# Graph attention with residual norms: one tile per slot for the closing work of the last layer, and two residual buffers

### What is the reference?

```python
q = (x @ Wq.T).reshape(b, n, 12, 32)
k = (x @ Wk.T).reshape(b, n, 12, 32)
v = (x @ Wv.T + bv).reshape(b, n, 12, 32)
bias = (adj + adj)[:, None]
scores = einsum('bqhd,bkhd->bhqk', q, k) * 384 ** -0.5 + bias
row_nonzero = any(scores != 0, axis=-1, keepdims=True)
scores = where(row_nonzero, scores, -inf)
p = nan_to_num(softmax(scores))
out = einsum('bhqk,bkhd->bqhd', p, v).reshape(b, n, h)
y = layernorm(x + out @ Wo.T + bo)
...
```

### What was edited?

In both attention layers y has two buffers with a load semaphore each, the residual of the next batch element but one is loaded once a result is stored, and the bias is added in early slots of the same batch element (before: slot 7 of 8, slot 11 of 12). In the last layer the four normalising operations on GpSimd, formerly all in slot 7, take slots 7, 8, 9 and 10; the four adjacency sums on ScalarE, formerly all in slot 7, take slots 3 to 6. ScalarE evicts the transposes 0 and 1 before the slot's exponentials, and VectorE computes both pairs of inverse row sums before it turns to the context and the fillers. The z tiles take two matmuls per token tile with 8 columns where three with 4 were, and VectorE adds the parts. Some x, v and z fillers change slots.

```diff
-            sp.dma_start(y[:], x_t[0]).then_inc(y_loaded, 16)
+            for b in range(2):
+                sp.dma_start(y[b][:], x_t[b]).then_inc(y_loaded[b], 16)
...
-                    sp.dma_start(out_t[i - 1], y[:]).then_inc(y_stored, 16)
+                    sp.dma_start(out_t[i - 1], y[1 - par][:]).then_inc(y_stored, 16)
+                if not first and not last:
                     sp.wait_ge(y_stored, i * 16)
-                    sp.dma_start(y[:], x_t[i]).then_inc(y_loaded, 16)
+                    sp.dma_start(y[1 - par][:], x_t[i + 1]).then_inc(y_loaded[1 - par], 16)
...
+            def finish(b, t):
+                tile = y[b % 2][:, t]
...
+                    pool.tensor_scalar(out=tile, in0=tile, scalar1=mean_var[:, t, 0:1],
+                                       scalar2=rstd[:, t:t + 1], op0=ALU.subtract, op1=ALU.mult).then_inc(y_ready, 1)
...
-                    if s == L.stats["finish"] and not first:
-                        finish(i - 1)
-                    if s == L.stats["bias"]:
-                        add_bias(i)
+                    if not first:
+                        for t in L.stats["finish"].get(s, ()):
+                            finish(i - 1, t)
+                    for t in L.stats["bias"].get(s, ()):
+                        add_bias(i, t)
...
+            def adj_sums(b, t):
                 act.wait_ge(adj_loaded, b * 16 + 16)
-                if not isinstance(b, int) or b > 0:
-                    act.wait_ge(z_done, b * NT)
-                for t in range(QT):
-                    ge(act, adj_summed, b * QT + t)
-                    act.activation(adj_junk[:], adj_sb[par][:, t], ACT.Copy, scale=-1.0,
-                                   accum_out=adj_nsum[:, t:t + 1]).then_inc(adj_summed, 1)
+                ge(act, z_done, (b - 1) * NT)
+                ge(act, adj_summed, b * QT + t)
+                act.activation(adj_junk[:], adj_sb[b % 2][:, t], ACT.Copy, scale=-1.0,
+                               accum_out=adj_nsum[:, b % 2, t:t + 1]).then_inc(adj_summed, 1)
...
                     if old and L.between:
                         transposed_out(b, n, 0)
+                        transposed_out(b, n, 1)
                     if s < NU:
                         exp_of(i, s, 0)
...
-                    if old:
+                    if old and not L.between:
                         transposed_out(b, n, 1)
...
-                dve.tensor_tensor(out=sum_nonzero[:, g], in0=bank[:, 0:QT * G].rearrange("p (t h) -> p t h", t=QT),
-                                  in1=adj_nsum[:].unsqueeze(2).broadcast_to([P, QT, G]),
-                                  op=ALU.not_equal).then_inc(z_done, 1)
+                sums = bank[:, 0:2 * QT * G].rearrange("p (t two h) -> p t two h", t=QT, two=2)
+                ge(dve, z_done, b * NT + g)
+                dve.tensor_tensor(out=k_part[:], in0=sums[:, :, 1], in1=adj_nsum[:, b % 2].unsqueeze(2).broadcast_to([P, QT, G]),
+                                  op=ALU.subtract).then_inc(z_part, 1)
+                dve.wait_ge(z_part, b * NT + (g + 1))
+                dve.scalar_tensor_tensor(out=sum_nonzero[:, g], in0=sums[:, :, 0], scalar=-1.0, in1=k_part[:],
+                                         op0=ALU.mult, op1=ALU.not_equal).then_inc(z_done, 1)
...
                     if L.between and s < NU:
                         inverses(i, s, 0)
+                        inverses(i, s, 1)
                     for before, m in products(i, s):
                         ctx_out(i - 1 if before else i, m, bank(("pv", m, s)))
                     for task in fill[:mid]:
                         filler(*task, s)
...
-                    if L.between and s < NU:
-                        inverses(i, s, 1)
...
-                    pe.matmul(bank[:, t * G:(t + 1) * G], q_t[:, g, toks], k_sums[:, g, 0], start=True, stop=False)
-                    pe.matmul(bank[:, t * G:(t + 1) * G], q_t[:, g, toks], k_sums[:, g, 1], start=False, stop=False)
-                    last = pe.matmul(bank[:, t * G:(t + 1) * G], q_l[:, g, toks], k_sums[:, g, 0], start=False, stop=True)
+                    cols = slice(t * 2 * G, (t + 1) * 2 * G)
+                    pe.matmul(bank[:, cols], q_t[:, g, toks], k_sums[:, g], start=True, stop=False)
+                    last = pe.matmul(bank[:, cols], q_l[:, g, toks], k_sums[:, g], start=False, stop=True)
...
-FIRST_STATS = {"squares": {2: (0, 1), 3: (2, 3)}, "finish_parts": {3: ("spread",), 5: (0, 1)}, "pow": 4, "finish": 6,
-               "bias": 7, "tail": {1: (0, 1), 2: (2, 3)}, "finish_order": ("spread", 0, 1)}
-LAST_FILL = {0: [("q", 2), ("o", 0)], 1: [("o", 1)], 2: [("k", 2), ("o", 2)], 3: [("x", 0), ("x", 1)],
-             4: [("o", 3), ("x", 2), ("z", 2)], 5: [("q", 0)], 6: [("k", 0), ("v", 0)], 7: [("v", 1)],
-             8: [("q", 1), ("z", 0)], 9: [("k", 1)], 10: [("v", 2)], 11: [("v", 3), ("z", 1)]}
-LAST_STATS = {"adj": 7, "finish_parts": {3: (0,), 5: (1,), 6: ("spread",)}, "pow": 6, "finish": 7, "bias": 11,
+FIRST_STATS = {"squares": {2: (0, 1), 3: (2, 3)}, "finish_parts": {3: ("spread",), 5: (0, 1)}, "pow": 4,
+               "finish": {6: (0, 1), 7: (2, 3)}, "bias": {2: (0, 1), 3: (2, 3)},
+               "tail": {1: (0, 1), 2: (2, 3)}, "finish_order": ("spread", 0, 1)}
+LAST_FILL = {0: [("q", 2), ("o", 0)], 1: [("o", 1)], 2: [("k", 2), ("o", 2)], 3: [("z", 2), ("x", 0)],
+             4: [("o", 3), ("x", 1), ("x", 2)], 5: [("q", 0)], 6: [("k", 0), ("v", 0)], 7: [("v", 1)],
+             8: [("q", 1), ("z", 0)], 9: [("k", 1)], 10: [("v", 2), ("v", 3)], 11: [("z", 1)]}
+LAST_STATS = {"adj": {3: 0, 4: 1, 5: 2, 6: 3}, "finish_parts": {3: (0,), 5: (1,), 6: ("spread",)}, "pow": 6,
+              "finish": {7: (0,), 8: (1,), 9: (2,), 10: (3,)}, "bias": {1: (0, 1), 2: (2, 3)},
```

More of the change, by code:

```diff
@@ L97, in attention_layer @@
         adj_sb = [sb(f"adj{b}", [P, QT, N]) for b in range(2)]
-        x_in, y = sb("x_in", [P, QT, D]), sb("y", [P, QT, D])
+        x_in = sb("x_in", [P, QT, D])
+        y = [sb(f"y{b}", [P, QT, D]) for b in range(2)]
         at_h, at_l = sb("at_h", [P, M3, N], F32R), sb("at_l", [P, M3, N], F32R)
@@ L117, in attention_layer @@
             k_sums = sb("k_sums", [P, NT, 2, G], F32R)
-            adj_nsum, sum_nonzero = sb("adj_nsum", [P, QT]), sb("sum_nonzero", [P, NT, QT, G])
+            adj_nsum, sum_nonzero = sb("adj_nsum", [P, 2, QT]), sb("sum_nonzero", [P, NT, QT, G])
+            k_part = sb("k_part", [P, QT, G])
             adj_junk = sb("adj_junk", [P, N])
@@ L124, in attention_layer @@
             sem(n) for n in ("first_in", "const_in", "consts_set", "w_hi", "w_lo"))
-        x_loaded, adj_loaded, y_loaded, y_stored = (sem(n) for n in ("x_loaded", "adj_loaded", "y_loaded", "y_stored"))
+        x_loaded, adj_loaded, y_stored = (sem(n) for n in ("x_loaded", "adj_loaded", "y_stored"))
+        y_loaded = [sem(f"y{b}_loaded") for b in range(2)]
         x_full, xt_hi, xt_lo = sem("x_full"), sem("xt_hi"), sem("xt_lo")
         qk_full, qk_hi, qk_done, v_full, v_done = (sem(n) for n in ("qk_full", "qk_hi", "qk_done", "v_full", "v_done"))
-        k_sum_hi = sem("k_sum_hi")
+        k_sum_hi, z_part = sem("k_sum_hi"), sem("z_part")
         k_masked, z_full, z_done, adj_summed = sem("k_masked"), sem("z_full"), sem("z_done"), sem("adj_summed")
@@ L142, in attention_layer @@
                "wk": staged(pt[:].rearrange("p a b c d -> p (a b c d)"), 2048, M3, W),
-               "wo": staged(probs[:].rearrange("p a b -> p (a b)"), 0, NT, D), "wv": y[:, 0:M3]}
+               "wo": staged(probs[:].rearrange("p a b -> p (a b)"), 0, NT, D), "wv": y[0][:, 0:M3]}
         halves = [("wq", wq_h, wq_l), ("wk", wk_h, wk_l), ("wv", wv_h, wv_l), ("wo", wo_h, wo_l)]
@@ L233, in batch @@
                     sp.wait_ge(y_ready, i * QT)
-                    sp.dma_start(out_t[i - 1], y[:]).then_inc(y_stored, 16)
+                    sp.dma_start(out_t[i - 1], y[1 - par][:]).then_inc(y_stored, 16)
+                if not first and not last:
                     sp.wait_ge(y_stored, i * 16)
-                    sp.dma_start(y[:], x_t[i]).then_inc(y_loaded, 16)
+                    sp.dma_start(y[1 - par][:], x_t[i + 1]).then_inc(y_loaded[1 - par], 16)
             loops(batch)
             sp.wait_ge(y_ready, B * QT)
-            sp.dma_start(out_t[B - 1], y[:]).then_inc(y_stored, 16)
+            sp.dma_start(out_t[B - 1], y[(B - 1) % 2][:]).then_inc(y_stored, 16)
             sp.wait_ge(y_stored, B * 16)
@@ L280, in pow_of @@
                 pool.tensor_tensor(out=rstd[:], in0=spread[:], in1=minus_half[:], op=ALU.pow).then_inc(rstd_ready, 1)
-            def finish(b):
+            def finish(b, t):
+                tile = y[b % 2][:, t]
                 if L.rms:
-                    for t in range(QT):
-                        pool.wait_ge(y_scaled, b * QT + (t + 1))
-                        pool.tensor_tensor(out=y[:, t], in0=y[:, t], in1=ga_row[:], op=ALU.add).then_inc(y_ready, 1)
```

(41 more changed lines are left out.)

### What did one profiled run look like?

How to read it: one execution, slowest core, us unless ns; L and a number is a source line. 1 busy time by engine, 2 the same in 40 slices (tenths; PEclk the granted TensorE clock), 3 DMA queues, 4 the chain that set the end, 5 groups by cost and what they waited for, 6 DMA issues and landing times. The chain is left out here.

```text
span 3590.9 us, 71298 instructions
## 1 busy us (share of the span) xinstructions
PE 3363.5 (94%) x23776; PEld 2690.5 (75%) x23776; DVE 2145.5 (60%) x5898; ACT 2174.5 (61%) x5133; POOL 1417.7 (39%) x1818
## 2 busy tenths in 40 slices
PE   7999999999999969999999995999999999999996
PEld 5777777777777658888888884777777777777774
DVE  4655656655556535555555554666666666666665
ACT  4666665666666534444444444777777777777775
POOL 2344334443334410110110112555656555565555
PEclk9999999999999989999999997999999999999998
DMA  3011111121111121111111113011111111111100
GB/s 99 13 59 57 39 39 39 48 68 39 39 39 39 36 104 53 62 52 61 64 50 61 65 41 108 13 40 40 40 40 40 48 57 40 40 51 40 40 19 28
DMA packets 103285, 175.09 MB, mean 49 GB/s; under 512 B 4288, under 2 KB 83392, under 8 KB 102976
## 3 DMA queue, kind: packets, MB, share of 16 engines
q1 hardware_dynamic: 102976, 171.21, 13.9%
HBM read 120.86 MB, written 37.75 MB: 44 GB/s over the span
## 5 line engine op out<-in xcount | busy, mean ns | idle before, releaser
L361 ACT ACTIVATE a_probs<-a_neg_s,a_neg_max 128x512 f32<-128x512 f32 x1280 | 911.6, 716 | 267.5 <-DVE a_neg_max L499 267.5
L499 DVE CUSTOM_DVE_ANT_0 a_neg_s<-a_sc,a_adj 128x512 f32<-128x512 f32 x1280 | 805.9, 685 | 58.3 <-PE a_sc L719 43.6
L370 ACT ACTIVATE a_pt<-a_tp 128x512 f32<-128x512 f32 x960 | 564.3, 588 | 420.1 <-PE a_tp L731 419.8
L731 PE MATMUL a_tp<-a_ident,a_probs 128*128 128x128 f32 x5120 | 726.7, 284 | 89.7 <-ACT a_pt L370 72.7
L731 PEld LDWEIGHTS a_tp<-a_ident,a_probs 128*128 128x128 f32 x5120 | 579.8, 144 | 304.5 <-issue 214.7
L274 POOL TENSOR_SCALAR a_probs<-a_probs,a_row_inv,a_row_keep 128x512 f32<-128x512 f32 x768 | 583.1, 769 | 549.7 <-DVE a_row_inv L512 549.7
L274 POOL TENSOR_SCALAR a_probs<-a_probs,a_row_inv 128x512 f32<-128x512 f32 x512 | 354.2, 711 | 704.1 <-DVE a_row_inv L512 704.1
L743 PE MATMUL a_rb<-a_pt,a_v 128*32 128x256 f32 (+1 forms) x5120 | 452.4, 399 | 2.5 <-ACT a_pt L370 1.5
L924 ACT ACTIVATE ff_tanh<-ff_ring,ff_b_half 128x512 f32<-128x512 f32 x192 | 132.2, 689 | 412.3 <-PE ff_ring L1069 412.2
L526 DVE TENSOR_TENSOR a_ct_l<-a_rb,a_ct_h 128x256 fp32r<-128x256 f32 x224 | 95.2, 425 | 464.2 <-ACT a_ct_h L377 464.2
L743 PEld LDWEIGHTS a_rb<-a_pt,a_v 128*32 128x32 f32 (+1 forms) x5120 | 231.1, 124 | 181.7 <-issue 70.8
(11 more groups left out here) (120 smaller groups left out, 6637.4 us busy)
## 6 DMA issues: line engine op xcount, KB each, us to landing
a_adj<-in_adj_dram SPq DMA_DIRECT2D x32, 1024.0 KB, 8.2
a_x_in<-in_x_dram SPq DMA_DIRECT2D x16, 768.0 KB, 6.3
a_y<-in_x_dram SPq DMA_DIRECT2D x16, 768.0 KB, 4.6
attended_dram<-a_y SPq DMA_DIRECT2D x16, 768.0 KB, 3.5
ff_a_in<-attended_dram SPq DMA_DIRECT2D x16, 768.0 KB, 4.6
ff_a_res<-ff_a_in SPq DMA_DIRECT2D x16, 768.0 KB, 3.5
ff_x_res<-in_x_dram SPq DMA_DIRECT2D x16, 768.0 KB, 4.5
layer_dram<-ff_y SPq DMA_DIRECT2D x16, 768.0 KB, 3.6
```

What stands on the lines that cost most here:

```text
L361: act.activation(probs[:, (4 * n + k) % PR], neg_s[:, (4 * n + k) % NR], ACT.Exp, scale=-1.0, bias=neg_max[:, n % 2, k:k + 1], accum_out=r ...
L370: act.activation(pt[:, m % 2, j, :, (t % 2) * P:(t % 2 + 1) * P], tp[:, k % 2].rearrange("p (c q) -> p c q", c=QT), ACT.Copy).then_inc(ev_ ...
L499: dve.tensor_tensor_reduce(out=neg_s[:, (4 * n + k) % NR], in0=sc[:, k], in1=adj_sb[par][:, t], scale=-L.adj_factor, scalar=3.0e38, op0=AL ...
L731: last = pe.transpose(tp[:, k % 2, c * P:(c + 1) * P], probs[:, (4 * n + k) % PR, c * P:(c + 1) * P], ident[:])
```

### How long did it take before?

| what | value |
|---|---|
| median of 3 executions | 3590.14 us (3586.99 to 3592.87) |
| the profiled execution's own time | 3592.69 us |
| its span | 3590.9 us |
| PE busy | 3363.5 us (94%) |
| ACT busy | 2174.5 us (61%) |
| DVE busy | 2145.5 us (60%) |
| POOL busy | 1417.7 us (39%) |
| granted TensorE clock, whole span | 0.971 |
| granted TensorE clock, 2520 to 2800 us (last layer) | 0.96 |

### What did the forecast say?

TensorE was taken to limit the last layer, busy all 6.40 us of an ordinary slot. 3.9 + 2.5 + 1.3 = 7.7 us per batch element, less 1.2, gives 6.5; in 15 elements 98 us: 3492 us, range 3450 to 3550.

### Did it help?

The kernel now needs 2.8% less time.

| | before | changed |
|---|---|---|
| median | 3589.68 us (3586.99 to 3592.87) | 3488.97 us (3484.72 to 3491.17) |
| ratio | | 0.972 (95% interval 0.9705 to 0.9734) |
| PE busy / span | 3363.5 / 3590.9 us | 3299.6 / 3487.4 us |
| granted clock, whole span | 0.971 | 0.984 |

The account below looks back on a forecast made before the run.

Parts of the forecast that it names:

- Step 1: Last layer: normalising operations dealt out one per slot fit GpSimd's idle time; stall and clock loss go, 3.9 us per batch element.
- The two slots of 6.75 us: Last layer: length expected for the two slots at the normalising block, which took 9.0 and 8.4 us before.
- Step 2: Last layer: evicting transpose 1 before two exponentials removes TensorE's wait; 2.5 of 3.8 us per batch element counted.
- The loop that the forecast named as the way to a slower kernel: Exponential 0 waits for transpose 1; a loop 0.7 us over a slot loses 8 us per batch element, 3600 us; slower 0.05.
- Step 3: Last layer: three z matmuls of four columns take 0.33 us; twelve fewer save 1.3 us per batch element.
- The deduction of 1.2 us for new waits: Last layer: taken off for waits showing once TensorE is faster: denser VectorE slots, three fillers in slot 4.
- the first layer would not move: First layer: stays as it is within a few us.
- the second buffer and the earlier bias take nothing off: Second buffer for y and earlier bias: claimed to take nothing off the chain.

### Why was the prediction right, and where its steps were not?

The forecast was 3492 us in a range of 3450 to 3550 us; the changed kernel takes 3488.97 us where the one before takes 3589.68. The sum is right to 3 us. Its steps are less so.

**The main cause.** In the last layer TensorE sets the pace, and it was made to stand by work that other engines did in blocks; such a stand could cost the clock of the matmuls behind it too. With all parts in, a batch element takes 78.57 us instead of 85.45: 2.4 us less idle time of TensorE, 1.3 us for twelve z matmuls fewer, and 3.2 us because the granted clock rose from 0.96 to 1.00. Over the last layer the time at the lower clock level fell from 126 to 32 us. No single part does this. Dealing the four normalising operations out is the largest if one asks what is lost without it (62.7 us, hardly apart from the 58.3 us of the new order of fillers), but put alone on top of the kernel before (with two residual buffers) it gives 16.7 us, less than the order of fillers alone (27.0 us). The largest wait before, for ScalarE's evictions (45.4 of 67.0 us in 1000 us), has no such run by itself, so what it is worth alone stays open.

**Step 1, the block of normalising operations and the clock behind it: 3.9 us per batch element.** The size fits the finished kernel: with the block put back it takes 3551.67 us, 62.7 us or 4.2 per element, about half of it the wait and half the clock. The step that failed is its reasoning: "Dealt out one per slot, an operation of 1.6 us fits into the idle time of GpSimd, so I expect stall and clock loss to go". It fits, and the stall behind GpSimd goes, but dealt out alone it leaves the clock at 0.80 in slot 9 behind another wait, 0.99 us in slot 8 for ScalarE's eviction, and slot 5 loses the clock more often than before. (The two slots of 6.75 us against which the step counts have no row behind them; they came to 13.1 us in the changed kernel.)

In the kernel before, GpSimd's block cost TensorE only about 0.8 us of waiting (9.8 us in 12 times); in the finished kernel with the block put back it costs 2.55 us. The difference is mostly that TensorE came late to the wait before: slot 8 took 7.06 us, not 5.68. Of these 1.4 us, 0.76 are the wait for an eviction, 0.45 the z matmuls (slot 8 grows so when they are put back) and 0.2 the adjacency sums (put back together with the normalisation they lengthen slot 8 by that, and the wait for GpSimd stays at 2.3 us). That wait for an eviction in slot 8 comes from the adjacency sums and the old eviction order together: with either put back without the other, slot 8 has none. Waits that overlap hide each other, so taking one away gives less than putting it back costs. That a step is on the chain of waits doesn't say that taking it off gives back its length.

**The clock.** With the block put back but TensorE given matmuls without use through the 2.55 us, the granted clock of the slot stayed at 1.00 in all of the batch elements 3 to 15, where it had fallen in all of them, and the time was 13.3 us shorter; so the wait brings the clock down there. The stores and loads of that time don't: the changed kernel keeps 1.00 in this slot with 260 GB/s beside it. It then fell in slot 4 instead, behind a wait of 0.90 us that the changed kernel has too. The changed kernel lost it there once, in its second batch element, and kept it in the thirteen after. Here the Trainium skill (TensorE: Matmul & The Clock Gate, What's actually happening) says that the window in which activity is watched is free-running and isn't reset when a kernel starts, so that the moment at which the clock changes depends on where the work lands in it; the runs agree in that the same slot keeps or loses the clock in different kernels and in batch elements of one, but none of them varies that alone. What decides it stays open.

**Step 2, transpose 1 evicted ahead of the exponentials: 2.5 us of 3.8.** Right in size: with the old order alone the kernel takes 3526.49 us, 37.5 us more or 2.5 per element. Not all of it is the wait that the forecast counted. TensorE's waits for ScalarE are 30.5 us in 1000 us instead of none, but those for VectorE are shorter, so all its waits together grow by some 1.4 us per element; another 11 us of the 37.5 are the clock, with 54 us at the lower level instead of 32. The loop that the forecast named as the way to a slower kernel doesn't close: ScalarE's idle time ahead of evictions is 24.1 us in two batch elements, where it was 34.6.

**Step 3, twelve z matmuls fewer: 1.3 us.** Mis-sized. Put back they cost 7.7 us, 0.5 per element, of which the difference between the sets of runs can be 4.6 us; by the traces a batch element takes 78.8 us with them and 78.6 without. The matmuls are 0.11 us each, but in slot 3 they stand just ahead of x transposes that wait for VectorE (0.5 us with more z matmuls, 0.9 us with fewer), and slot 9 is 0.44 us shorter with them.

**What the sum left out.** The deduction of 1.2 us for new waits was of the right kind and too small: TensorE waits 1.8 us for the attended sum of o 3 in slot 4 and 0.3 us for VectorE's eviction in slot 9. The fillers aren't the reason for the first, since it stays with their old order. The new order of fillers isn't in the sum as a gain at all, yet with the old one the kernel takes 3547.24 us, 58.3 more: slots 10 and 11 take 13.5 us instead of 11.6, since slot 10 starved TensorE and slot 11 overfilled it, and slot 5 takes about 8.5 us instead of 6.9, since the clock falls there. So it is partly luck that the total came out within 3 us: a gain that was left out stood in for steps that alone give less than was counted.

**The rest.** That the first layer would not move holds (0.9 us at its last store). That the second buffer and the earlier bias take nothing off holds: alone they make the kernel 0.26% slower (3601.40 us against 3594.62). The traces show 0.25 us more in slot 8, some 4 us in all, and 132 us at the lower clock level instead of 126, some 3 us; why isn't known.

### What carries over to other kernels?

Where one engine sets the pace and several others hold it up at the same place, weigh them together: measure each part both alone and taken out of the finished kernel, because waits that overlap make the first number small (16.7 us here) and the second large (62.7 us), and neither can be added up. Look for gains in slots with too little work for the limiting engine too, as they turn into a wait in the slot after. Count what a wait costs in the clock of the matmuls behind it, and expect a cured place to move the loss elsewhere.

### What did the runs show of the hardware?

VectorE's small operation on the row flags, two columns wide, which comes just ahead of each reciprocal of the row sums, has a median of 161 ns in the changed kernel but a mean of 320 and a maximum of 647; before, the mean was 184. Of the 384 in the changed kernel 146 take over 250 ns, and 145 of these fall under GpSimd's scaling and end within 60 ns of the end of one of its operations; before, 47 took as long. Timeline of the changed kernel:

```profile
2720.06 1.52 POOL L279 TENSOR_SCALAR a_probs<-a_probs,a_row_inv,a_row_keep 128x512 f32<-128x512 f32 x2 [3.68 <-DVE a_row_inv L523]
...
2721.00 0.59 DVE L520 SCALAR_TENSOR_TENSOR a_row_keep<-a_neg_max,a_sum_nonzero 128x2 f32<-128x2 f32 x1 [1.17 <-ACT a_probs L365]
```

It ends at 2721.59 us, just as GpSimd ends at 2721.58. The Trainium skill (SBUF — State Buffer, SBUF: two separate sides) describes a pair of ports for which GpSimd and a VectorE instruction with two inputs from SBUF compete, and which the one that starts first holds for its whole instruction; this trace agrees. It is most of why VectorE's busy time rose from 2145.5 to 2212.9 us: 384 operations at 136 ns more are 52 us. TensorE paid nothing for it that shows: between 2300 and 3300 us of the changed kernel it doesn't wait for GpSimd's scaling.
